# A vision-transformer block on one core: keys of two images in one score product, the bias product first, and the stages in a new order

## What was changed

- Scores: before, each image and head had a product of its own, with 64 columns of `k64` (its 38 keys and 26 that belong to others) as weights, over 64 rows. After, a pair of images shares one product for each head: the two images' keys alternate in 76 columns, image 0's values in rows 0 to 63, image 1's in rows 64 to 127, and zeros elsewhere. The queries of both images lie on the same two halves. There are 256 such products in place of 512.
- The copies of queries and keys from PSUM are each made in two parts, one for each image of a pair.
- All of `k64` (128 rows, 2,432 values each) is zeroed once, where 64 rows of a 32-column slack a buffer were; the first copies of keys wait for it.
- Softmax and the product with the values use 76 partitions in place of 128, with the values of the two images on alternating partitions.
- ln1_b is loaded ahead of the pixels with a semaphore of its own, and the bias product has key -0.213 in place of 0.684. The split of the position rows (`high_rows`, `low_rows`) is a stage of its own.
- The first four tiles have listed keys, of which one differs (1.998), and a number of other offsets change by some hundredths to tenths.

```diff
-SLACK64 = 32
+KEYED = 2 * TOKENS
...
-    return float(t)
+    return (0.000, 1.000, 1.998, 3.000)[t] if t < 4 else float(t)
...
-        ("q64", [KEY, 2, GROUP64], F32), ("k64", [KEY, 2, GROUP64 + SLACK64], F32),
+        ("q64", [P, 2, GROUP_PAIRS, IMAGE64], F32), ("k64", [P, 2, GROUP_PAIRS, IMAGE64, 2], F32),
...
-    def keys64(side, g, pair, half):
-        return side[:, g % 2, 0:GROUP64].rearrange("k (t g) -> k t g", g=HEADS)[:, :, 4 * pair + 2 * half:4 * pair + 2 * half + 2]
...
+    def side_of(b):
+        return slice(KEY * b, KEY * b + KEY)
+
+    def queries_of(b, g):
+        return q64[side_of(b), g % 2]
+
+    def keys_of(b, g):
+
+        return k64[side_of(b), g % 2, :, :, b]
+
+    def two_groups(of_image, pair, half):
+        return of_image.rearrange("k i (t g) -> k i t g", g=HEADS)[:, :, :, 4 * pair + 2 * half:4 * pair + 2 * half + 2]
+
+    def projected(b, pair, rows):
+        return banks[rows, PROJ + pair, 0:2 * GROUP].rearrange("k (n i c t) -> k c i t n", n=2, c=2, t=TOKENS)[:, b]
...
         return x.rearrange("p b (h q) -> p b h q", q=TOKENS)
 
...
         sp.dma_start(wtok32[:], a["w_tok"]).then_inc(wtok_loaded, 16)
         sp.dma_start(g1[:], a["ln1_g"]).then_inc(wtok_loaded, 16)
+        sp.dma_start(b1[:], a["ln1_b"]).then_inc(b1_loaded, 16)
...
+            for dst, src in ((bias_row[:], a["tok_bias"].partition_broadcast(P)),
                              (g2_row[:], a["ln2_g"].partition_broadcast(P)), (is_patch[:], a["is_patch"]),
...
-                sp.dma_start(vbd[64 * b:64 * b + TOKENS, g % 2, pair, :, b, :],
+                sp.dma_start(vbd[b:KEYED:2, g % 2, pair, :, b, :],
...
-            pool.wait_ge(consts_loaded, 16 * 6)
+            pool.wait_ge(b1_loaded, 16)
...
         def shares(g):
             pool.wait_ge(share_ready, g + 1)
...
-                 once(-0.500, widen_shift), once(2.958, zero_values), once(2.237, zero_slack),
...
+                 once(-0.90, widen_shift), once(2.950, zero_values), once(2.079, zero_slack),
...
-        act.wait_ge(consts_loaded, 16 * 6)
-        nc.scalar.activation(rows_hl[:, 0], rows40[:], ACT.Copy).then_inc(rows_hi, 1)
+
+        def high_rows():
+            act.wait_ge(consts_loaded, 16 * 5)
+            nc.scalar.activation(rows_hl[:, 0], rows40[:], ACT.Copy).then_inc(rows_hi, 1)
...
         def even_keys(side, part, pair):
             def stage(g):
                 act.wait_ge(proj_made, 4 * g + 2 * part + pair + 1)
+                if g == 0 and part:
+                    act.wait_ge(slack_zero, 1)
                 if g >= 2 and pair == 0:
                     act.wait_ge(score_made, g - 1)
-                nc.scalar.activation(keys64(side, g, pair, 0), projected(pair, slice(0, KEY)), ACT.Copy,
-                                     scale=1 / W_SCALE).then_inc(proj_even, 1)
+                for b in range(2):
+                    last = nc.scalar.activation(two_groups(side(b, g), pair, 0), projected(b, pair, slice(0, KEY)),
+                                                ACT.Copy, scale=1 / W_SCALE)
+                last.then_inc(proj_even, 1)
             return stage
...
-                 once(0.108, attention_weights), once(5.659, router_weights), once(25.486, grow),
...
+                 once(0.315, attention_weights), once(5.659, router_weights), once(25.486, grow), once(0.250, high_rows),
...
         def token_weights():
             dve.wait_ge(wtok_hi, 1)
             nc.vector.tensor_tensor(wtok[:, 1], wtok_g[:], wtok[:, 0], ALU.subtract).then_inc(wtok_ready, 1)
+
+        def low_rows():
             dve.wait_ge(rows_hi, 1)
             nc.vector.tensor_tensor(rows_hl[:, 1], rows40[:], rows_hl[:, 0], ALU.subtract).then_inc(rows_ready, 1)
...
-                 once(-0.582, token_weights), once(0.274, attention_weights), once(0.878, query_weights),
+                 once(-0.333, token_weights), once(0.12, low_rows), once(0.274, attention_weights), once(0.878, query_weights),
...
-        def score(image):
-            pair, b = image // 2, image % 2
-
+        def score(pair, half):
             def stage(g):
-                if image == 0:
+                if (pair, half) == (0, 0):
                     pe.wait_ge(proj_even, 4 * g + 4)
                     pe.wait_ge(proj_odd, 4 * g + 4)
-                    if g == 0:
-                        pe.wait_ge(slack_zero, 1)
-                for h in range(HEADS):
-                    at = image * IMAGE64 + TOKENS * h
-                    last = nc.tensor.matmul(
-                        banks[KEY * b:KEY * b + KEY, PROJ + pair, TOKENS * h:TOKENS * h + TOKENS],
-                        k64[:, g % 2, at:at + KEY], q64[:, g % 2, at:at + TOKENS], start=True, stop=True)
-                if image == GROUP_IMAGES - 1:
+                for h in range(HEADS // 2 * half, HEADS // 2 * (half + 1)):
+                    last = nc.tensor.matmul(banks[0:KEYED, PROJ + pair, TOKENS * h:TOKENS * h + TOKENS],
+                                            k64[:, g % 2, pair, TOKENS * h:TOKENS * h + TOKENS].rearrange("k t b -> k (t b)"),
+                                            q64[:, g % 2, pair, TOKENS * h:TOKENS * h + TOKENS], start=True, stop=True)
+                if (pair, half) == (1, 1):
                     last.then_inc(score_made, 1)
             return stage
...
-                        prob[:, g % 2, pair, h:IMAGE64:HEADS],
-                        vbd[:, g % 2, pair, h].rearrange("p b d -> p (b d)"), start=True, stop=True)
+                        prob[0:KEYED, g % 2, pair, h:IMAGE64:HEADS],
+                        vbd[0:KEYED, g % 2, pair, h].rearrange("p b d -> p (b d)"), start=True, stop=True)
...
         in_order((TILES, tile_key, [(-0.061, transpose_z(0)), (0.041, transpose_z(1)), (0.302, embed), (0.833, pick_rows),
-                                    (1.309, transpose_x), (1.644, values), (6.489, transpose_x4), (6.756, router)]),
+                                    (1.309, transpose_x), (1.629, values), (6.489, transpose_x4), (6.756, router)]),
                  (GROUPS, group_key, [(-0.208, project(0, 0)), (-0.135, project(0, 1)), (0.083, project(1, 0)), (0.247, project(1, 1)),
-                                      (0.438, score(0)), (0.670, score(1)), (0.699, score(2)), (0.716, score(3)),
+                                      (0.458, score(0, 0)), (0.670, score(0, 1)), (0.699, score(1, 0)), (0.714, score(1, 1)),
                                       (1.225, mix(0, 0)), (1.252, mix(0, 1)), (1.481, mix(1, 0)), (1.528, mix(1, 1))]),
                  (TILES, shared_key, [(-0.535, shared_gates), (-0.391, shared_ups), (0.066, shared_b), (0.602, shared_down(0)),
                                       (0.628, shared_down(1))]),
-                 once(0.684, bias_product), once(25.420, rank),
```

More of the change, by code:

```diff
@@ L94, in piece_key @@
     if n < 20:
-        return 23.052 + 0.3878 * (n - 10)
+        return 23.048 + 0.3878 * (n - 10)
     return (26.845, 27.480, 29.018, 31.467)[n - 20]
@@ L275, in both @@
         return [sem(f"{name}{s}") for s in range(2)]
+    b1_loaded = sem("b1_loaded")
     consts_loaded, wtok_loaded, m_loaded, m_qk_loaded, route_loaded, spare_zero = sems(
@@ L337, in scores @@
     def scores():
-        return banks[:, PROJ:PROJ + 2, 0:IMAGE64]
+        return banks[0:KEYED, PROJ:PROJ + 2, 0:IMAGE64]
     def down_bank(t):
@@ L363, in load_constants @@
         def load_constants():
-            for dst, src in ((b1[:], a["ln1_b"]), (bias_row[:], a["tok_bias"].partition_broadcast(P)),
+            for dst, src in ((bias_row[:], a["tok_bias"].partition_broadcast(P)),
                              (g2_row[:], a["ln2_g"].partition_broadcast(P)), (is_patch[:], a["is_patch"]),
@@ L448, in store_xn @@
             sp.dma_start(rows_of(xn_d, t), xn[:, t % 2]).then_inc(xn_stored[t % 2], 16)
[L450 to L453, removed]
+        in_order((TILES, tile_key, [(-2.261, load_pixels), (0.929, store_tokens), (1.250, store_values),
+                                    (5.110, load_residuals), (6.627, store_h1), (7.169, store_xn)]),
+                 (GROUPS, group_key, [(-0.412, load_values(0)), (-0.249, load_values(1)), (-0.115, load_values(2)), (0.129, load_values(3)), (1.054, store_attention(0)), (1.163, store_attention(1))]),
+                 (TILES, shared_key, [(-0.189, load_shared_residual), (0.986, store_shared)]),
                  (PIECES, lambda n: 1.0 if n < 2 else piece_key(n - 2) + 0.15, [(-0.146, load_piece)]),
@@ L489, in zero_slack @@
             pool.wait_ge(m_ready, 1)
-            nc.gpsimd.memset(k64[:, :, GROUP64:], 0.0).then_inc(slack_zero, 1)
+            nc.gpsimd.memset(k64[:], 0.0).then_inc(slack_zero, 1)
         def zero_products():
@@ L500, in shares @@
             pool.wait_ge(share_ready, g + 1)
-            nc.gpsimd.tensor_tensor(by_head(prob[:, g % 2]), by_head(prob[:, g % 2]),
-                                    share[:, g % 2].unsqueeze(2).to_broadcast([P, 2 * HEADS, TOKENS]), ALU.mult
```

(55 more changed lines are left out.)

6 lines of the change are left out of this document (2 added, 4 removed).

## The program it belongs to

```python
x = layernorm(patches, ln1_g, ln1_b)
x = layernorm(x @ W + bias, ln2_g, ln2_b) + pe
h = concatenate([cls_tok, cls_token + cls_pos_embedding, x])        # 38 rows an image
n = _layernorm(h)
q = (n @ Mq).reshape(B, 8, 38, 64); k = (n @ Mk).reshape(B, 8, 38, 64)
v = (n @ Mv).reshape(B, 8, 38, 32)
att = softmax(q k^T / 8, over the queries)
h = h + (att reshaped to (B, 38, 8, 38)) times v
n = _layernorm(h)
h = h + shared(n) + sum of the top 2 of 7 experts of n, by their weights
```

## The kernel as it stood

| | before |
|---|---|
| time, median of 3 (lowest to highest) | 786.78 us (786.17 to 787.5) |
| the profiled execution: its time, its span | 786.46 us, 784.6 us |
| TensorE busy | 698.2 us (89%) |
| TensorE weight loads | 604.3 us (77%) |
| VectorE, ScalarE, GpSimd busy | 431.8, 360.5, 295.8 us |
| mean granted clock of TensorE | 0.92 |
| score products (L1232) | 1,024 records, 61.6 us |
| products of probabilities and values (L1248) | 512 records, 46.8 us |

### Profiler output for the unedited kernel

The page is one execution under the profiler, slowest core; times in us unless marked ns, Lnnn a source line. Parts: engine busy times, 40 slices in busy tenths (PEclk is TensorE's granted clock), DMA queues, the critical chain, the costliest instruction groups (busy, mean ns, idle before and its releaser), DMA issues.

```text
span 784.6 us, 20010 instructions
## 1 busy us (share of the span) xinstructions
PE 698.2 (89%) x7380; PEld 604.3 (77%) x7380; DVE 431.8 (55%) x955; ACT 360.5 (46%) x665; POOL 295.8 (38%) x377
## 2 busy tenths in 40 slices
PE   3588999999999999998786728999999999999992
PEld 3367888889988989897675616888888888888881
DVE  4577656766655655475588962444444444444441
ACT  3345445446655555574644322444444444444441
POOL 2343333334333432343411440534534534534522
PEclk9689979989999999997897858999999999999996
DMA  5354323333333222246663260323223223313322
GB/s 193 115 141 134 104 76 85 109 87 98 87 87 92 78 71 78 85 142 185 209 204 108 94 187 1 48 36 54 46 35 53 46 34 53 44 37 53 42 28 26
DMA packets 62405, 68.36 MB, mean 87 GB/s; under 512 B 26084, under 2 KB 54796, under 8 KB 62196
## 3 DMA queue, kind: packets, MB, share of 16 engines
q1 hardware_dynamic: 52740, 54.34, 23.2%
q0 software_dynamic: 9600, 13.11, 10.7%
HBM read 45.94 MB, written 21.76 MB: 86 GB/s over the span
## 4 chain that ended last, share of the span: by engine, by line
PE 79%; DVE 10%; ACT 3%; issue 3%; DMA 2%; POOL 2%; SPq 0%; DVEq 0%; ACTq 0%
PE banks L1406 23%; PE banks L1425 10%; PE banks L1279 8%; PE banks L1232 7%; PE banks L1214 6%; PE banks L1166 6%; PE banks L1248 5%; PE banks L1321 4%; PE banks L1432 2%; PE banks L1156 2%; DVE expert_w L956 1%; PE banks L1193 1%; PE banks L1367 1%; DVE prob L879 1%; DVE most L877 1%
## 5 line engine op out<-in xcount | busy, mean ns | idle before, releaser
L1406 PE MATMUL banks<-xh,expert_w 128*128 128x256 f16 x1650 | 194.8, 275 | 10.3 <-issue 10.3
L1406 PEld LDWEIGHTS banks<-xh,expert_w 128*128 x1650 | 160.6, 99 | 32.5 <-issue 10.7
L561 POOL DMA_INDIRECT out<-yo,add_at x50 | 79.8, 1595 | 171.2 <-ACT yo L761 163.6
L1279 PE MATMUL banks<-xTs,expert_w 128*128 128x128 f16 x1254 | 88.5, 233 | 15.3 <-DVE prod_a L915 12.7
L734 ACT ACTIVATE silu<-banks 128x512 f32<-128x512 f32 x75 | 44.8, 597 | 113.2 <-PE banks L1406 113.2
L1425 PE MATMUL banks<-expert_w,hT 128*128 x750 | 94.2, 273 | 2.3 <-DVE hT L1107 2.0
L1279 PEld LDWEIGHTS banks<-xTs,expert_w 128*128 128x128 f16 x1254 | 80.9, 105 | 18.7 <-issue 17.0
L1085 DVE SCALAR_TENSOR_TENSOR prod<-banks,silu 128x512 f32<-128x512 f32 x50 | 34.6, 692 | 91.4 <-ACT silu L734 91.4
L1425 PEld LDWEIGHTS banks<-expert_w,hT 128*128 128x128 f16 x750 | 73.2, 98 | 11.4 <-issue 2.9
L1214 PE MATMUL banks<-xnT,mqk 128*128 128x152 f16 x768 | 65.4, 241 | 6.5 <-DVE prob L879 4.2
L472 POOL TENSOR_TENSOR sd<-mv,pow_consts 128x1 f32<-128x1 f32 x76 | 22.3, 294 | 129.6 <-DVE mv L814 46.6
(11 more groups left out here) (183 smaller groups left out, 1076.6 us busy)
## 6 DMA issues: line engine op xcount, KB each, us to landing
w_stage<-in_pieces SPq DMA_DIRECT2D x24, 768.0 KB, 4.6
pix<-in_patches SPq DMA_DIRECT2D x19, 384.0 KB, 4.4
h_d<-h SPq DMA_DIRECT2D x19, 128.0 KB, 3.8
v_d<-v SPq DMA_DIRECT2D x19, 128.0 KB, 2.0
vbd<-v_d SPq DMA_DIRECT2D x64, 38.0 KB
attn_d<-ob SPq DMA_DIRECT2D x32, 76.0 KB
h1t<-h_d SPq DMA_DIRECT2D x19, 128.0 KB, 2.9
attn_t<-attn_d SPq DMA_DIRECT2D x19, 128.0 KB, 2.9
```

The source lines that it names most:

```text
L561: pool.indirect_dma_start(out[:], bass.IndirectOffsetOnAxis(ap=add_at[:, SLOT_HALVES * t.k + half:SLOT_HALVES * t.k + half + 1], axis=0), ...
L1279: last = nc.tensor.matmul(banks[:, bank, at:at + P], w[:, d, wp, cols:cols + P], xTs[:, t, xp, d], start=d == 0 and (wp, xp) == (0, 0), st ...
L1406: last = nc.tensor.matmul(banks[:, bank, ROUTED_TILE * block:ROUTED_TILE * block + ROUTED_TILE], pieces(d, wp, slice(cols + P * block, col ...
```

## Measured

New time over old: 0.9625, so faster.

The changed kernel took 753.48 us (median of 4, 751.17 to 757.49) against 786.47 us, a ratio of 0.9625 with a 95% interval of 0.9578 to 0.9673 (the two medians alone give 0.958). The profiled execution took 754.09 us and has a span of 752.3 us; its mean granted clock is 0.947, where it was 0.92.

A forecast was written before the change was run, and what follows sets the result against it. The prediction took TensorE to set the pace where the change acts. Its terms, 24 us from the scores, less 6 for copy latency, plus 2 at the start, gave 20 us and 767 us, range 757 to 777.

The forecast's parts named there:

- TensorE bounds the front half: From 150 us on, over 200 us: TensorE busy 98% and 99%, other engines 37 to 63%; taking its work shortens the time.
- halving the score products: Scores: 512 records at an estimated 70 ns, 36 us, in place of 1,024 worth about 60 us; 24 us gained.
- took 6 us back: Between query and key products and scores: some latency of the split copies will show, costing 6 of the 24 us.
- forecast 10 to 13: Split query and key copies: 0.6 to 0.8 us more per group on either engine, 10 to 13 us over 16 groups.
- The gain at the start: At the start: 3 us gained, of which zeroing the key buffers may cost 1; 2 us in the sum.
- the bias product and a copy: At the start: 2.61 us product in the chain and 0.42 us copy holding the first normalization; 3 us gained.
- zeroing the keys: At the start: zeroing all the key buffers on GpSimd may cost 1 of the 3 us gained.
- the sum of the front half: Scores, copies and start together: 24 - 6 + 2, or 20 us; the routed stage behind merely moves forward.

## Afterwards

### Why the prediction was right in direction and too small

- That TensorE bounds the front half (98% and 99% busy, the busiest of the others, VectorE, at 62%), and that halving the score products would shorten it, was right. The prediction put one of the 512 remaining records at 70 ns and the gain at 24 us; it took 77.9 ns, 39.9 us in all instead of 61.6, and gained 21.7 us.
- The prediction took 6 us back, because the copies of queries and keys are cut in two and TensorE, with less work, covers less of their latency. The size was right: TensorE's idle time between first and last score rose by 6.8 us. The copies did become longer by what was forecast (9.8 us on ScalarE and 10.5 us on VectorE, forecast 10 to 13), but they account for only a part of the idle time: TensorE's waits that name them rose from 0.9 to 2.7 us. Some 2.8 us of idle time came with the higher clock alone: the kernel with old copies and old score products, but over 128 rows, was idle for 12.4 us instead of 9.6. The new scores without the rest of the change made it 14.4 us. A wait of 1.2 us for a load of the values is seen only in the whole change. That the total came out at the forecast size is in part luck.
- The gain at the start was put at 2 us (3 for the bias product and a copy, less 1 for zeroing the keys). The first scores came 4.4 us earlier. The bias product did leave its place behind the first embedding (2.6 us), at the price of first transposes that start 0.7 us later; nothing shows a gain from the copy, as the first embedding starts at 13.73 us instead of 13.58. What was missed is that behind the early product TensorE has already left its lower level, and runs the first embedding in 2.14 us instead of 3.84. The zeroing took 2.12 us on GpSimd, and the first scores still came early.
- The step that failed is the sum of the front half: it took the durations of every other product as fixed, so it had no term for the granted clock, though 0.95 stood in the row that it used. The groups of the 2,754 other products of that stretch took 10.3 us less (266.6 to 256.3), as the clock there rose from 0.95 to 0.99; overlap between groups gave another 3.4 us, also without a term. The terms as measured are 21.7 - 6.8 + 4.4 + 10.3 + 3.4, less 0.7 us behind the last score: 32.3 us, where the forecast had 20. This is why 753.5 us was measured and not 767.

The main cause of the outcome is the score product. With the new scores alone the kernel took 759.62 us against 785.48, which is 25.9 of the 33 us. The change in it has two parts: half as many records (21.7 us less of TensorE), and a clock that falls once or twice between first and last score in place of six times. That the 64 rows of the old product bring falls is shown most directly by one run: the old score products, as many and as costly as before but over 128 rows of which 64 hold zeros, made the kernel 8.4 us faster (777.04 us, ratio 0.9892) with no product saved, and left the other products of the stretch at 256.2 us, the same as in the whole change.

The early bias product gives the rest, some 4 to 5 us of start. Alone it measured 9.2 us, but the excess was clock again: two falls in place of six, although the score products kept their 64 rows; and with the 128 rows in place it left the stretch of the scores at 298.1 us. So the gain in clock can't be divided for good between the two. Against the kernel before, the zeros shortened that stretch by 8.7 us; with the bias product already early, by 2.0 us. And with all of the change but the new scores the other products of the stretch took 261.5 us: of their 10.3 us, 5.1 were gained there, and the new scores on top bring the other 5.2. The new scores alone (25.9 us) and everything else (9.1 us) sum to 35.0 us against 33.0 for the whole. With the old score products, the new order of all stages brought nothing that can be measured: 776.38 us with it, 776.25 us without.

What stays open: what makes the clock fall at one run of score products and not at the next (two to six falls in the profiles with 64 rows, and the number changes with edits that leave the scores as they are); whether the 76 columns of the new product help beside its 128 rows; why neighbouring groups overlap more; and what makes up the 2 us of new idle time that neither the clock nor the copies account for.

### What to carry to other kernels

A gain measured alone in such a kernel can be clock that another part of the change would have won anyway, so compare the stretches of the profiles and not only the times, and count the falls in each.

### What the hardware showed that was not expected

- The granted clock fell from 1.00 to 0.50 while TensorE was busy without a gap, at 106 us of the kernel before, during score products of 64 rows and 64 columns; the same stage with 128 rows kept 1.00. In the four profiles with 64-row scores nine of 16 falls came with no wait around them, in the four with 128-row scores none of five.
- One kernel scatters with its clock: the kernel before took 778.59 us at a mean of 0.939 and 787.39 us at 0.920, though at 0.938 and 0.939 it still spans 778.59 to 783.25 us.
- The first microseconds run at the lower level although the profile prints a clock of 1.00 there: the first 18 embedding products took 3.84 us, and 2.14 us with a product of 4.80 us ahead of them.
- A record of 128x76 fp32 weights with 38 columns moved costs 77.9 ns of TensorE's time, one of 64x64 weights 58.4 to 60.2 ns, and one of 128x64 weights 58.4 ns (59.8 us for 1,024): twice the rows cost nothing, and the record with 12 more columns costs 19.5 ns more.
